# First batch by token halves, and the third batch's projections moved ahead, in a fused adaLN mixer and MLP kernel

### Which function is being tuned?

```python
def _L0_attn_ref(x, w_qkv, w_swiglu, w_out):
    qkv = _rms(x) @ w_qkv.T
    q, k, v = jnp.split(qkv, 3, axis=-1)
    q = _rms(q)
    k = _rms(k)
    w = jnp.exp(k)
    kv_cum = jnp.cumsum(w * v, axis=1)
    w_cum = jnp.cumsum(w, axis=1)
    y = jax.nn.sigmoid(q) * (kv_cum / (w_cum + 1e-06))
    uv = y @ w_swiglu.T
    u, g = jnp.split(uv, 2, axis=-1)
    return x + u * jax.nn.silu(g) @ w_out.T

# x (16, 256, 256) float32, hidden 1024; mod is silu(c) @ wmod in six parts
h = _layernorm(x, axis=-1) * (1 + ca) + sa
x = x + ga * _L0_attn_ref(h, L0_attn_w_qkv, L0_attn_w_swiglu, L0_attn_w_out)
h = _layernorm(x, axis=-1) * (1 + cb) + sb
x = x + gb * _L0_ffn_ref(h, L0_ffn_w_gate, L0_ffn_w_up, L0_ffn_w_down)
```

### What was edited?

In the first batch, the transposes of h, its high and low parts, the scale of k, the exponential and the product w * v are each done for one token tile at a time, with a semaphore for each; the transposes of the two tiles go to two PSUM banks. The two filler matmuls (`keep_clock`) are deleted, and the first of the two modulation-row products runs ahead of the transposes. The first projection waits for weights chunk by chunk. The cumulative sums of the first batch also wait for the second batch's low part of h. The third batch's statistics, h, transposes and projections move ahead in all engines' lists: on TensorE from between the expansion steps of the second batch to around the first contraction step of the first. The last expansion step of the first batch then waits for the copies of the third batch's projections. VectorE makes the second batch's reciprocals and y ahead of the last gating of the first batch. Several splits of weight chunks change places on ScalarE and GpSimd, and one load of modulation rows is issued sooner. One preparation of the rms scale for the third batch moves from VectorE to ScalarE.

```diff
--- before.py
+++ after.py
@@ -182,6 +182,7 @@
         mps = [bank[6], bank[7]]
 
         first_ps = [acc_d, mps[1]]
+        first_hT = [mps[0], acc_d]
 
         gate_raw = mps[0][:, 0:GATE_CH * NBATCH]
         gate_turned = mps[0][0:GATE_CH * NBATCH, D:D + P]
@@ -216,6 +217,10 @@
         wwhi_half = sem("wwhi_half")
         wwlo_half = sem("wwlo_half")
         yT_half = sem("yT_half")
+        hT_half = sem("hT_half")
+        hThi_half = sem("hThi_half")
+        hTlo_half = sem("hTlo_half")
+        rk_half = sem("rk_half")
         yThi_half = sem("yThi_half")
         yTlo_half = sem("yTlo_half")
         row_step = sem("row_step")
@@ -492,13 +497,13 @@
             store_rows(0)
             load_x_again(0)
             chunks(12, 13)
+            sp.wait_ge(rows_stored[0], 16)
+            load_rows1(2)
             sp.wait_ge(h_done, TPB * 2)
             load_x(at(3))
             chunks(14)
             chunks(15)
             chunks(16)
-            sp.wait_ge(rows_stored[0], 16)
-            load_rows1(2)
             chunks(17)
             store_rows(1)
             store_rows(2)
@@ -560,14 +565,18 @@
                 inv_sqrt(r1[:, B[2], :], ms[:, B[2], :], TPB, r1_ready)
 
             def qk_scale(b):
-                pool.wait_ge(arg_ready, 2 * (b + 1))
+                pool.wait_ge(arg_ready, 2 * (b + 1) + 1)
                 inv_sqrt(rqk[:, :, :].rearrange("p t s -> p (t s)"), qk_arg[:, :, :].rearrange("p t s -> p (t s)"),
                          2 * TPB, rqk_ready)
 
-            def qk_scale_first(s, ready):
-
-                pool.wait_ge(arg_ready, 2 - s)
-                inv_sqrt(rqk[:, :, s], qk_arg[:, :, s], TPB, ready)
+            def k_scale_first(t):
+
+                pool.wait_ge(arg_ready, t + 1)
+                inv_sqrt(rqk[:, t, 1:2], qk_arg[:, t, 1:2], 1, (rk_half, rk_ready)[t])
+
+            def q_scale_first():
+                pool.wait_ge(arg_ready, 3)
+                inv_sqrt(rqk[:, :, 0], qk_arg[:, :, 0], TPB, rqk_ready)
 
             def kv_first():
 
@@ -639,34 +648,33 @@
                                base=-1, pattern=[[1, P]], channel_multiplier=-1).then_inc(cst_made, 1)
             ln1_scale(0)
             pool.wait_ge(h_done, TPB)
-            split(3, 4)
+            split(3)
             ln1_scale(1)
             rms_scale(at(0))
-            split(5)
-            qk_scale_first(1, rk_ready)
-            split(6)
-            qk_scale_first(0, rqk_ready)
+            k_scale_first(0)
+            split(4)
+            k_scale_first(1)
+            q_scale_first()
             kv_first()
             rms_scale(at(1))
+            pool.wait_ge(y_ready, 1)
+            split(5, 6)
+            qk_scale(1)
             ln1_scale(2)
-            pool.wait_ge(y_ready, 1)
-            split(7)
-            qk_scale(1)
-            split(8)
+            split(7, 8)
             pool.wait_ge(ww_sum, 2)
-            split(9, 10)
+            split(9)
             low(s_step(0, 0), 0)
-            split(11)
+            rms_scale(at(2))
+            split(10, 11)
             low(s_step(0, 1), 1)
-            split(12, 13)
+            split(12)
             low(s_step(0, 2), 2)
-            split(14)
+            split(13, 14)
             low(s_step(0, 3), 3)
-            pool.wait_ge(h_done, TPB * 3)
             b = 1
             split(15, 16, 17)
             low(s_step(b, 0), 0)
-            rms_scale(at(2))
             ln2_scale(0)
             pool.wait_ge(h2_done, TPB)
             low(s_step(b, 1), 1)
@@ -746,11 +754,17 @@
                         se.wait_ge(sq_done, 2 * TPB * b)
                     elif b:
                         se.wait_ge(hsq_ready, TPB * b)
-                        se.wait_ge(sq_done, TPB * (t + 1))
+                        se.wait_ge(sq_done, 2 * TPB)
                     else:
                         se.wait_ge(rep_ps, 2)
                     se.activation(junk[:, t, :], hx[:, B[4], t, :], ACT.Square,
                                   accum_out=hsq[:, B[2], t:t + 1]).then_inc(hsq_ready, 1)
+
+            def hT_hi_first(t):
+
+                se.wait_ge((hT_half, hT_ps)[t], 1)
+                se.activation(hT_hi[:, :, t * P:(t + 1) * P], by_feat(first_hT[t])[:, :, 0:P],
+                              ACT.Copy).then_inc((hThi_half, hThi_ready)[t], 1)
 
             def hT_hi_part(B):
                 se.wait_ge(hT_ps, B[0] + 1)
@@ -766,6 +780,14 @@
                     se.wait_ge(r1_ready, B[0] + 1)
                 se.activation(tok[:, B[2], t, 2 * D:3 * D], gt_ps[bk][:, 0:D], ACT.Copy,
                               scale=r1[:, B[2], t:t + 1]).then_inc(v_out, 1)
+
+            def qk_square_first(t, s, after):
+
+                se.wait_ge(qk_ps, t + 1)
+                se.wait_ge(hsq_ready, TPB)
+                se.wait_ge(sq_done, after)
+                se.activation(junk[:, s, :], up_ps[t][:, s * D:(s + 1) * D], ACT.Square,
+                              accum_out=qk_sq[:, t, s:s + 1]).then_inc(sq_done, 1)
 
             def qk_squares(B, t, bk, order=(0, 1)):
                 b = B[0]
@@ -777,8 +799,6 @@
                             se.wait_ge(sq_done, 2 * TPB * b)
                     else:
                         se.wait_ge(sq_done, 2 * TPB * b + s + 1)
-                        if isinstance(b, int) and b == 0 and s == 0:
-                            se.wait_ge(hsq_ready, TPB + 1)
                     se.activation(junk[:, s, :], up_ps[bk][:, s * D:(s + 1) * D], ACT.Square,
                                   accum_out=qk_sq[:, t, s:s + 1]).then_inc(sq_done, 1)
 
@@ -798,12 +818,11 @@
                     q = tok[:, B[2], t, 0:D]
                     se.activation(q, q, ACT.Tanh, scale=rqk[:, t, 0:1]).then_inc(thq_ready, 1)
 
-            def exp_first():
-
-                se.wait_ge(rk_ready, 1)
-                for t in range(TPB):
-                    se.activation(tok[:, 0, t, D:2 * D], up_ps[t][:, D:2 * D], ACT.Exp,
-                                  scale=rqk[:, t, 1:2]).then_inc(w_ready, 1)
+            def exp_first(t):
+
+                se.wait_ge((rk_half, rk_ready)[t], 1)
+                se.activation(tok[:, 0, t, D:2 * D], up_ps[t][:, D:2 * D], ACT.Exp,
+                              scale=rqk[:, t, 1:2]).then_inc(w_ready, 1)
 
             def tanh_q_first():
                 se.wait_ge(rqk_ready, 1)
@@ -826,13 +845,14 @@
                     se.wait_ge(v_out, t + 1)
                     se.activation(ww_parts[t][0], tok[:, 0, t, D:3 * D], ACT.Copy).then_inc(ready, 1)
 
-            def rms_prep_second():
-
-                se.wait_ge(hsq_ready, 2 * TPB)
-                se.activation(ms[:, 1, :], hsq[:, 1, :], ACT.Copy, scale=1.0 / D, bias=EPS_RMS).then_inc(ms_ready, 1)
-                se.wait_ge(ms_ready, 2)
+            def rms_prep(B):
+
+                b, p = B[0], B[2]
+                se.wait_ge(hsq_ready, TPB * (b + 1))
+                se.activation(ms[:, p, :], hsq[:, p, :], ACT.Copy, scale=1.0 / D, bias=EPS_RMS).then_inc(ms_ready, 1)
+                se.wait_ge(ms_ready, b + 1)
                 for s, f in enumerate((4 * EPS_RMS, EPS_RMS)):
-                    se.activation(ems[:, 1, :, s], ms[:, 1, :], ACT.Copy, scale=f).then_inc(ems_ready, 1)
+                    se.activation(ems[:, p, :, s], ms[:, p, :], ACT.Copy, scale=f).then_inc(ems_ready, 1)
 
             def yT_hi_first():
 
@@ -926,33 +946,38 @@
             se.activation(c_th[:, :, :], c_sb[:, :, :], ACT.Tanh, scale=0.5).then_inc(cth_ready, 1)
             split(0)
             rep_part(0)
-            split(1, 2, 3, 4)
-            hT_hi_part(at(0))
+            split(1, 2)
+            hT_hi_first(0)
+            hT_hi_first(1)
+            split(3)
             rep_part(1)
+            split(4)
             h_squares(at(0))
+            qk_square_first(0, 1, 0)
+            qk_square_first(0, 0, 0)
             rows_part(0)
-            split(5)
-            qk_squares(at(0), 0, 0)
-            split(6)
-            h_squares(at(1), [0])
-            qk_squares(at(0), 1, 1, (1, 0))
+            exp_first(0)
+            qk_square_first(1, 1, 1)
             hT_hi_part(at(1))
-            exp_first()
+            qk_square_first(1, 0, 2)
+            exp_first(1)
             ww_hi_first()
             tanh_q_first()
-            h_squares(at(1), [1])
             kv_first()
-            rms_prep_second()
+            h_squares(at(1))
+            rms_prep(at(1))
             rows_part(1)
+            split(5)
             qk_part(at(1), 0, 0)
-            split(7)
+            split(6)
             yT_hi_first()
             v_out_part(at(1), 0, 0)
             qk_part(at(1), 1, 1)
             v_out_part(at(1), 1, 1)
+            split(7)
+            exp_part(at(1))
+            tanh_s(0, 0)
             split(8)
-            tanh_s(0, 0)
-            exp_part(at(1))
             split(9)
             gate_out_part()
             ww_hi_part(at(1))
@@ -961,29 +986,32 @@
             high(s_step(0, 0), 0)
             split(11)
```

(133 more changed lines are left out.)

### What did one profiled run look like?

How to read it: one execution, slowest core, us unless ns; L and a number is a source line. 1 busy time by engine, 2 the same in 40 slices (tenths; PEclk the granted TensorE clock), 3 DMA queues, 4 the chain that set the end, 5 groups by cost and what they waited for, 6 DMA issues and landing times.

```text
span 645.8 us, 14256 instructions
## 1 busy us (share of the span) xinstructions
PE 638.3 (99%) x5117; PEld 620.0 (96%) x5117; DVE 529.4 (82%) x944; ACT 297.1 (46%) x684; POOL 305.5 (47%) x263
## 2 busy tenths in 40 slices
PE   9999999999999999999999999999999999999997
PEld 6789999999999999999999999999999999999997
DVE  6798889788788888879788788888879888587465
ACT  6766644353534535354353534435354353533222
POOL 5685854444445444354454444444445444434320
PEclk9999999999999999999999999999999999999999
DMA  8454023242312424132242313324132142213100
GB/s 324 158 153 132 2 66 99 74 123 69 86 57 70 111 73 119 37 87 73 73 122 73 92 46 73 106 73 122 38 99 57 57 106 57 61 31 73 43 24 19
DMA packets 48703, 54.26 MB, mean 84 GB/s; under 512 B 5568, under 2 KB 29952, under 8 KB 48672
## 3 DMA queue, kind: packets, MB, share of 16 engines
q1 hardware_dynamic: 48672, 53.88, 29.1%
HBM read 39.34 MB, written 14.52 MB: 83 GB/s over the span
## 4 chain that ended last, share of the span: by engine, by line
PE 92%; DVE 4%; POOL 2%; issue 1%; ACT 1%; DVEq 0%; ACTq 0%; POOLq 0%
PE bank L1494 17%; PE bank L1495 17%; PE bank L1496 17%; PE bank L1519 9%; PE bank L1520 9%; PE bank L1521 9%; PE bank L1597 3%; PE bank L1599 3%; PE bank L1598 3%; POOL a_lo L551 1%; PE bank L1714 1%; PE bank L1709 1%; PE bank L1719 1%; PE bank L1628 1%; POOL w_lo L345 1%
## 5 line engine op out<-in xcount | busy, mean ns | idle before, releaser
L551 POOL TENSOR_TENSOR a_lo<-act,a_hi 128x512 fp32r<-128x512 f32 x123 | 165.0, 1342 | 230.4 <-ACT a_hi L725 226.6
L725 ACT ACTIVATE a_hi<-act 128x512 fp32r<-128x512 f32 x127 | 80.1, 631 | 214.5 <-DVE act L1055 214.5
L1494 PE MATMUL bank<-yT_hi,w_hi 128*128 128x256 f32 x512 | 143.7, 281 | 1.5 <-DVE yT_lo L1195 1.1
L1495 PE MATMUL bank<-h2T_lo,w_hi 128*128 128x256 f32 x512 | 143.4, 280 | 0.0
L1496 PE MATMUL bank<-h2T_hi,w_lo 128*128 128x256 f32 x512 | 143.1, 280 | 0.0
L1494 PE MATMUL bank<-h2T_hi,w_hi 128*128 128x256 f32 x512 | 143.0, 279 | 0.0
L1495 PE MATMUL bank<-yT_lo,w_hi 128*128 128x256 f32 x512 | 143.0, 279 | 0.0
L1496 PE MATMUL bank<-yT_hi,w_lo 128*128 128x256 f32 x512 | 142.8, 279 | 0.0
L1519 PE MATMUL bank<-w_hi,a_hi 128*128 128x256 f32 x496 | 139.4, 281 | 0.3 <-POOL a_lo L551 0.2
L1520 PE MATMUL bank<-w_lo,a_hi 128*128 128x256 f32 x496 | 139.5, 281 | 0.0
L1521 PE MATMUL bank<-w_hi,a_lo 128*128 128x256 f32 x496 | 139.4, 281 | 0.0
(11 more groups left out here) (161 smaller groups left out, 1078.7 us busy)
## 6 DMA issues: line engine op xcount, KB each, us to landing
rows<-mod_rows SPq DMA_DIRECT2D x30, 256.0 KB, 3.8
stage<-weights SPq DMA_DIRECT2D x27, 256.0 KB, 5.0
h_blocks_dram<-stage SPq DMA_DIRECT2D x104, 64.0 KB, 1.9
stage<-h_blocks_dram SPq DMA_DIRECT2D x26, 256.0 KB, 3.2
hx<-x SPq DMA_DIRECT2D x16, 256.0 KB, 4.0
x_again<-x SPq DMA_DIRECT2D x16, 256.0 KB, 3.8
out<-x SPq DMA_DIRECT2D x15, 256.0 KB, 2.1
y_blocks_dram<-stage SPq DMA_DIRECT2D x52, 64.0 KB, 1.8
```

The costliest lines, as they stand in the source:

```text
L551: pool.tensor_tensor(a_lo[:, s, :], act[:, s % NACT, :], a_hi[:, s, :].bitcast(F32), ALU.subtract).then_inc(alo_ready, 1)
L725: se.activation(a_hi[:, s, :], act[:, s % NACT, :], ACT.Copy).then_inc(ahi_ready, 1)
L1494: pe.matmul(out, w_hi[:, c:c + P], hi, start=k == 0, stop=False)
L1495: pe.matmul(out, w_hi[:, c:c + P], lo, start=False, stop=False)
```

### How long did it take before?

| what | value |
|---|---|
| time, median of 3 runs | 647.88 us (647.66 to 648.04) |
| the profiled execution's own time | 647.52 us |
| its span | 645.8 us |
| TensorE matmul busy | 638.3 us (99%), 5117 matmuls |
| VectorE busy | 529.4 us (82%) |
| ScalarE busy | 297.1 us (46%) |
| GpSimd busy | 305.5 us (47%) |
| chain that ended last | PE 92%, DVE 4%, POOL 2%, issue 1%, ACT 1% |

### Did it help?

The kernel now needs 1.6% more time.

The changed kernel takes 658.34 us (656.81 to 660.26, 4 runs) against 647.96 us (647.66 to 648.13) on the same chips. The ratio is 1.0162, 95% interval 1.0127 to 1.0197: 1.6% slower, where 0.1% faster was forecast.

The account below looks back on a forecast made before the run. TensorE, 99% busy, was taken to set the span; 0.2 to 0.3 us kept of the front plus 0.4 us at the second batch's step made about 0.7 us, giving 647.2 us, range 645.9 to 648.7.

Parts of the forecast that it names:

- Half of the modulation-row product moves ahead of the transposes, which gains 0.65 us at the start: Start of TensorE: 0.9 us of row matmuls replace the filler; first projection near 11.0 us instead of 11.66.
- The sums of the first batch keep the gain, as each token half is scaled on its own: First batch: the path by exp, sums and first contraction should keep the 0.65 us won at the start.
- The second batch's sums are ready no sooner than before, which costs most of the 0.65 us: Second batch's sums: GpSimd's splits and VectorE's statistics lengthen the 0.6 us wait; 0.2 to 0.3 us of the gain kept.
- The 1.1 us wait ahead of the first hidden step stays: TensorE ahead of the first hidden step: a fixed chain behind the sums keeps its 1.1 us idle stretch.
- The third batch's h has time, since TensorE gets its projections in the same place and they take longer than it does: Third batch: h (1.53 + 0.87 us of VectorE) comes some ten microseconds sooner, covered by TensorE's longer projections there.
- Of the waits around the end of the first batch, 0.4 us goes and 0.2 us stays: End of the first batch on TensorE: 0.4 us goes as the transposed y has time; 0.2 us stays.
- the strongest way to the other side: First batch's last gating: VectorE hands over the hidden tile about 1.5 us late, the last contraction waits; 649.3 us.

Follow-up runs that it names:

- first batch's part alone: Changed kernel with the third batch's h, transposes and projections back at their old places, against the kernel before: 654.75 us, ratio 1.0105.
- third batch's part: Kernel before with only the third batch's h, transposes, projections and the splits and copies around them moved as in the changed kernel: 654.92 us, ratio 1.0106.

### Why was the prediction wrong?

The main cause: the change makes TensorE wait for late data in the first 77 us, and in its profiled run a stretch at half clock followed three times. The span grew by 12.2 us, 6.6 us of it idle TensorE and 5.6 us matmuls running slower. In the table, TensorE's time from one batch's cumulative sums to the next batch's, in us, with the kernel that takes one cause away in the last column:

| stretch | before | changed | with one cause taken away |
|---|---|---|---|
| start to sums of batch 1 | 19.97 | 22.99 | 21.34: a run with the same work there and no fall of the clock near 20 us |
| batch 1 to batch 2 | 14.01 | 16.63 | 14.89: two orders put back |
| batch 2 to batch 3 | 32.87 | 36.71 | 35.27: waits filled with unread matmuls, no fall |
| batch 3 to batch 4 | 36.11 | 37.71 | 36.17: the same kernel, no fall |
| batch 4 to the end | 542.8 | 544.0 | 542.8: third batch moved alone, three small rms steps back on VectorE |

So the three falls make about 4.6 us of the 12.2 in that run. Two orders make 1.7 us: the third batch's statistics queued ahead of the second batch's scale arguments on VectorE, and a weight split of GpSimd running beside VectorE's sum. The moved third batch adds 2.4 us from the second to the third batch's sums (35.25 us when it is moved alone, without a fall), 1.8 us of it a wait at its own sums, and by lengthening ScalarE's list a stall of ScalarE at both turns of its loop. Each part alone makes the kernel 1.05% slower; together it is 1.6%, so the two overlap.

Point by point:

- **Half of the modulation-row product moves ahead of the transposes, which gains 0.65 us at the start.** The step failed. The half did move, but it takes 0.9 us where the deleted fillers took 0.46 us, so from the rows of the kernel before the gain could be 0.5 us at most; the transposes began at 9.87 us instead of 9.18 us, 0.2 to 0.3 us of it from a later end of the work ahead. ScalarE's list was not followed at all. It now makes the high parts of h, splits a weight chunk and only then copies the second batch's rows out of PSUM, for which the first projection waits; TensorE stood 0.6 us for that copy and started the projection at 12.13 us instead of 11.66. Without that wait the projection would have started at about 11.5 us (an estimate, 12.13 less 0.64).
- **The sums of the first batch keep the gain, as each token half is scaled on its own.** They started 3.0 us late. VectorE came to the second batch's h 1.5 us later than before, in part because the first half's scale argument, for which it waited 0.6 us on ScalarE, now stands ahead of it, and it was slow at it (1.91 us for a pair of instructions that took 0.88 us before, with a GpSimd split beside it), which made the transposes wait 0.6 us; then the clock fell to half between 19 and 20 us and the second modulation product took 3.31 us instead of 1.82. With the waits filled by unread matmuls no fall was left and these sums started 1.0 us sooner, at 21.99 us. In the profiled runs of three other kernels with the same first batch the clock did not fall there and they started at 21.27 to 21.36 us.
- **The second batch's sums are ready no sooner than before, which costs most of the 0.65 us.** The direction was right and the size was not, and this is the term of the sum that failed worst: they came 5.6 us later, with a wait of 3.0 us instead of 0.6 us. The forecast saw that VectorE's statistics and GpSimd's two splits stand ahead of the scales, but let them cost no more than the gain of the start. Between the two batches' sums 2.6 us were lost. The statistics ahead of the scale arguments made the w*v pair start 0.9 us later, counted from the first batch's sums, than with the order put back. Beside a GpSimd split the sum of w and w*v took 1.66 us instead of 0.69 us, and the w*v pair 1.85 us instead of 1.06 us. With one split moved behind the sum, and the statistics behind the scale arguments, the wait fell to 1.3 us; the time ratio of the first batch's part alone went from 1.0105 to 1.0047, and of the whole change from 1.0162 to 1.0124. In both pairs the runs with the orders put back also had a higher mean clock, and a fall near 20 us lies ahead of both orders: the part that is theirs for certain is the 1.7 us in the table. The Trainium skill, GPSIMD Engine Reference, section 1 Specifications, says that GpSimd and VectorE share SBUF interfaces and contend when a VectorE instruction has two SBUF inputs. The slowed ones have two such inputs, so the trace agrees; the statistics, with one input, took 0.74 us with a split beside them and, with the two orders put back, 0.74 us without one.
- **The 1.1 us wait ahead of the first hidden step stays.** It did, at 1.3 us.
- **The third batch's h has time, since TensorE gets its projections in the same place and they take longer than it does.** True for the place where it was looked at: no wait arose at those transposes or projections. But what covers the move there is missing 30 us later. VectorE's scale arguments and w*v of the third batch stayed at their old places, w*v behind the fourth batch's statistics and h, while TensorE no longer had that batch's projections (between four and five microseconds of it) ahead of that batch's sums, and it waited 1.78 us there, where it had not waited before. The same wait appears with the third batch moved alone. No run moved VectorE's work along with it, so that this would cure it is argued, not shown.
- **Of the waits around the end of the first batch, 0.4 us goes and 0.2 us stays.** The wait of 0.4 us did go. The wait of 0.2 us for the low part of the last hidden tile became 0.5 us, with another of 0.4 us later: the strongest way to the other side that the prediction named, at a third of its 1.5 us.
- **The clock was left out, a term put at nothing.** The granted clock of the kernel before was 1.00 wherever it was read, and the prediction took it as given. Three stretches at 0.50 came in the profiled run, behind the waits of 0.6 and 0.6 us, of 3.0 us and of 1.78 us. The Trainium skill, TensorE: Matmul & The Clock Gate, Part 1, describes these two states, 1.2 GHz when idle and 2.4 GHz when busy; the falls behind idle stretches agree, and so does their absence when the waits were filled. A wait is not always followed by one: with the third batch moved alone, the profiled run had the same wait of 1.78 us and no fall. The mean clock varied between runs of one kernel, and the changed kernel's times go with it: 659.8 and 660.3 us at 0.992, 656.9 and 656.8 us at 0.997 and 0.996. Filling the waits shortened the profiled run by 3.8 us and the median by only 1.6 us, and left it 1.4% slower than before: the falls are a part of the loss, and the late data is the rest.
- **The loop was left out.** The change touches nothing in the loop, and still the stretch from the fourth batch's sums to the end grew by 1.1 us (by 3.6 us with the third batch moved alone). ScalarE waited 2.05 us in the whole change, and 3.1 us with the third batch alone, behind each of the two turns of its loop, with 25 instead of 15 packets on the instruction queue. With three small instructions moved back to VectorE, in the kernel with the third batch moved alone, both went, and the ratio of the third batch's part fell from 1.0106 to 1.0054. The Trainium skill, Advanced Engine Details and Errata, section ISA Cache, gives an engine other than TensorE 32 KB of instruction cache in only two lines of 256 instructions each. A loop that fits or not by where its first instruction lies agrees with that; the lines themselves no run here shows, so that this is why the three instructions matter is argued.

What stays open: how much of the 1.0047 that is left of the first part belongs to the first wait of 0.6 us, to the second, or to a slower start; how much of the two orders' gain between medians is chance in the falls of the clock; why the two faster runs of the changed kernel were no slower than the one with filled waits; and why the stall at the loop's turn costs the whole change less than the third batch's part alone.

### What carries over to other kernels?

Where the bottleneck engine is 99% busy, a reordering has at most its few idle stretches to win (2.3 us in the first 75 us here) and far more to lose, so for each product that moves, trace the chain that feeds the bottleneck's next wait, and move the feeding work along with it. Price an instruction by what runs beside it at its new place, not by its old duration: look for GpSimd work beside VectorE instructions with two SBUF inputs. After any edit ahead of a loop compare the packets of the instruction queue and each engine's waits for issue at the loop's turns; here three instructions were worth half a per cent.

### What was not expected of the hardware?

- Three ScalarE instructions more ahead of the loop brought ten more instruction packets and a stall of 2.0 to 3.2 us behind each turn of ScalarE's loop; with them gone it was none.
- Two waits of TensorE of 0.6 us each, at 11.5 and 16.6 us, were enough to be followed by a stretch at half clock near 20 us in the profiled run of the change, while the same two waits in other runs (the first part alone, its profiled run) were not followed by one there.
- A GpSimd split of 1.3 us stretched the w*v pair of VectorE to 1.92 us, where before, with a split beside its first half only, it took 1.06 us; and splits beside the 512-column sum took it from 0.69 to 1.66 us.
